# Two graph-attention layers: vectors landed as rows, fewer matmuls on zeros, and the way back's weights made in the first two steps

## What was changed

`w_att`, `a_gat` and `b_fc` land as five rows of 128 contiguous elements, one transpose turns them and VectorE copies them to columns; W_gat is loaded from the SyncE queue behind W_fc; b_att has a semaphore of its own. The matmuls on zeros ahead of the first transposes are 6 instead of 12. `second_weights` moves from behind preparation 1 to the end of step 1 on VectorE; the two matmuls that serve `take_weights` move on TensorE from ahead of step 1 to the end of step 2, and `take_weights` to the end of step 2.

```diff
@@ -50,7 +50,7 @@
 FLAG_PAIR = PAIRS - 3
 EARLY = 6
 PLAIN = 5
-WARM = 12
+WARM = 6
 
 
 SLOTS = 12
@@ -111,8 +111,9 @@
         fac, low, nlow = (sb(n, [P, TILES], F32) for n in ("fac", "low", "nlow"))
         eps, minus_half = sb("eps", [P, GROUP], F32), sb("minus_half", [P, GROUP], F32)
         minus1, one = sb("minus1", [P, 1], F32), sb("one", [P, 1], F32)
-        b_col, row_mean, b_att_sb = (sb(n, [P, 1], F32) for n in ("b_col", "row_mean", "b_att_sb"))
-        a_cols = sb("a_cols", [P, 4], F32)
+        row_mean, b_att_sb = sb("row_mean", [P, 1], F32), sb("b_att_sb", [P, 1], F32)
+        a_cols = sb("a_cols", [P, 5], F32)
+        b_col = a_cols[:, 4:5]
         dconst, w1sd, a_sum = sb("dconst", [P, 4], F32), sb("w1sd", [P, 4], F32), sb("a_sum", [P, 2], F32)
         linv1, var1, rstd1, shift1 = (sb(n, [P, GROUP], F32) for n in ("linv1", "var1", "rstd1", "shift1"))
         stats1, mv1 = sb("stats1", [P, GROUP, 6], F32), sb("mv1", [P, GROUP, 2], F32)
@@ -150,7 +151,8 @@
         w0, w1 = prep(22, 0, [D]), prep(22, 128, [D + 4])
         wcat, last_rep, bias_last, ones = (prep(22, n, [w]) for n, w in ((384, COLS), (640, P), (768, D), (896, P)))
         wT = prep(23, 0, [2 * D])
-        w_ps, wa_ps = banks[:, 0, 0:2 * D], banks[:, 1, 0:6]
+        a_rows = prep(19, 0, [D])[0:5, :]
+        w_ps, a_ps, wa_ps = banks[:, 0, 0:2 * D], banks[:, 1, 0:5], banks[:, 0, 2 * D:2 * D + 6]
 
         plan = pieces()
         first_of = [GROUP * k for k in range(STEPS + 1)]
@@ -179,6 +181,7 @@
             "ident_ready", "ident16_ready", "consts_ready", "pool_step", "warm_ready"))
         prep_step, w0_ready, w1sd_ready, w_made, back_ready, dconst_ready, w_turned, wT_ready, wa_done = (sem(n) for n in (
             "prep_step", "w0_ready", "w1sd_ready", "w_made", "back_ready", "dconst_ready", "w_turned", "wT_ready", "wa_done"))
+        a_turned, a_ready, b_att_landed = sem("a_turned"), sem("a_ready"), sem("b_att_landed")
         x_turned, xT_ready, h_ready, e_ready, e_held, g_ready, hi_ready, feat_ready = (sem(n) for n in (
             "x_turned", "xT_ready", "h_ready", "e_ready", "e_held", "g_ready", "hi_ready", "feat_ready"))
         converted, mask_turned, stored, stored_dve, grown_act, grown_dve, ring_used = (sem(n) for n in (
@@ -257,12 +260,10 @@
         @block.sync
         def _(sp):
             sp.dma_start(w0, w_fc).then_inc(w_landed, 16)
+            sp.dma_start(w1[:, 0:D], w_gat).then_inc(w_landed, 16)
             for g in range(4):
                 sp.dma_start(x_sb[:, 8 * g:8 * g + 8, :].rearrange("p (q b) f -> p q (b f)", b=2),
                              x_rows[:, 4 * g:4 * g + 4, :]).then_inc(x_landed[g], 16)
-                if g < 2:
-                    sp.dma_start(a_cols[:, g:g + 1], w_att.rearrange("(s d o) -> s d o", s=2, o=1)[g]
-                                 ).then_inc(a_landed, 16)
             for i, (k, t, s, freed) in enumerate(plan):
                 if freed:
                     sp.wait_ge(converted, freed)
@@ -364,11 +365,10 @@
 
         @block.scalar
         def _(act):
-            act.dma_start(w1[:, 0:D], w_gat).then_inc(w_landed, 16)
-            for s in range(2):
-                act.dma_start(a_cols[:, 2 + s:3 + s], a_gat.rearrange("(s d) o -> s d o", s=2)[s]).then_inc(a_landed, 16)
-            act.dma_start(b_col[:, :], b_fc.rearrange("(d o) -> d o", o=1)).then_inc(a_landed, 16)
-            act.dma_start(b_att_sb[:, :], b_att.to_broadcast([P, 1])).then_inc(a_landed, 16)
+            act.dma_start(a_rows[0:2, :], w_att.rearrange("(s d) -> s d", s=2)).then_inc(a_landed, 16)
+            act.dma_start(a_rows[2:4, :], a_gat.rearrange("(s d) o -> s (d o)", s=2)).then_inc(a_landed, 16)
+            act.dma_start(a_rows[4:5, :], b_fc.rearrange("(o d) -> o d", o=1)).then_inc(a_landed, 16)
+            act.dma_start(b_att_sb[:, :], b_att.to_broadcast([P, 1])).then_inc(b_att_landed, 16)
             act.wait_ge(consts_ready, 6)
             act.dma_start(bias_last[P - 1:P, :], b_fc.rearrange("(o d) -> o d", o=1)).then_inc(bias_landed, 16)
             act.wait_ge(warm_ready, 1)
@@ -581,21 +581,24 @@
                 link(nc.vector.tensor_reduce(row_mean[:, :], w0, AX.X, ALU.add))
                 dve.wait_ge(w_turned, 1)
                 nc.vector.tensor_copy(wT, w_ps).then_inc(wT_ready, 1)
+                dve.wait_ge(a_turned, 1)
+                nc.vector.tensor_copy(a_cols[:, :], a_ps).then_inc(a_ready, 1)
                 link(nc.vector.tensor_scalar(row_mean[:, :], row_mean[:, :], 1.0 / D, None, ALU.mult))
                 nc.vector.tensor_scalar(wcat[:, 0:D - 1], w0[:, 0:D - 1], row_mean[:, :], None, ALU.subtract)
                 nc.vector.memset(dconst[:, 2:4], 0.0)
-                dve.wait_ge(a_landed, 16 * 6)
                 dve.wait_ge(wa_done, 1)
                 nc.vector.tensor_copy(wcat[:, D - 1:D + 3], wa_ps[:, 0:4]).then_inc(w0_ready, 1)
                 nc.vector.tensor_copy(w1sd[:, 0:2], wa_ps[:, 2:4])
                 nc.vector.tensor_copy(dconst[:, 1:2], wa_ps[:, 5:6])
+                dve.wait_ge(b_att_landed, 16)
                 nc.vector.tensor_tensor(dconst[:, 0:1], wa_ps[:, 4:5], b_att_sb[:, :], ALU.add).then_inc(dconst_ready, 1)
 
             def second_weights():
                 dve.wait_ge(ident_ready, 1)
                 dve.wait_ge(dconst_ready, 1)
+                dve.wait_ge(a_ready, 1)
                 nc.vector.tensor_copy(last_rep, ident[:, P - 1:P].to_broadcast([P, P]))
-                link(nc.vector.tensor_scalar(w1sd[:, 2:4], w1sd[:, 0:2], b_col[:, :], None, ALU.mult))
+                link(nc.vector.tensor_scalar(w1sd[:, 2:4], w1sd[:, 0:2], b_col, None, ALU.mult))
                 nc.vector.tensor_copy(w1[:, D:D + 4], w1sd[:, :]).then_inc(w1sd_ready, 1)
 
             def take_weights():
@@ -771,8 +774,6 @@
             first_weights()
             for p in range(PREPS):
                 weigh(p)
-                if p == 1:
-                    second_weights()
                 if 2 <= p < 2 + GROUP:
                     convert(p - 2)
             for k in range(1, STEPS + 1):
@@ -799,6 +800,8 @@
                         widen(k - 1, n)
                     mask_part(0, 0, 0)
                 if k == 1:
+                    second_weights()
+                if k == 2:
                     take_weights()
                 if s == 1 and g >= 1:
                     sums_in(g - 1)
@@ -1000,12 +1003,14 @@
             pe.wait_ge(w_landed, 16 * 2)
             nc.tensor.transpose(w_ps[:, 0:D], w0, ident[:, :])
             nc.tensor.transpose(w_ps[:, D:2 * D], w1[:, 0:D], ident[:, :]).then_inc(w_turned, 1)
+            pe.wait_ge(a_landed, 16 * 3)
+            nc.tensor.transpose(a_ps, a_rows, ident[0:5, 0:5]).then_inc(a_turned, 1)
             turn_x(0)
             pe.wait_ge(wT_ready, 1)
-            pe.wait_ge(a_landed, 16 * 6)
+            pe.wait_ge(a_ready, 1)
             nc.tensor.matmul(wa_ps[:, 0:2], wT[:, 0:D], a_cols[:, 0:2], start=True, stop=True)
             nc.tensor.matmul(wa_ps[:, 2:4], wT[:, D:2 * D], a_cols[:, 2:4], start=True, stop=True)
-            nc.tensor.matmul(wa_ps[:, 4:6], b_col[:, :].to_broadcast([P, P]), a_cols[:, 0:2], start=True, stop=True
+            nc.tensor.matmul(wa_ps[:, 4:6], b_col.to_broadcast([P, P]), a_cols[:, 0:2], start=True, stop=True
                              ).then_inc(wa_done, 1)
             turn_x(1)
             pe.wait_ge(w0_ready, 1)
@@ -1016,10 +1021,6 @@
                     turn_x(p + 2)
                 if 3 <= p < 3 + GROUP:
                     turn_masks(p - 3)
-            pe.wait_ge(g_ready, PREPS)
-            pe.wait_ge(w1sd_ready, 1)
-            nc.tensor.matmul(h_ps[:, 0, 0, 0:D + 2], last_rep, w1[:, 0:D + 2], start=True, stop=True)
-            nc.tensor.matmul(h_ps[:, 0, 1, 0:4], ones, w1[:, D:D + 4], start=True, stop=True).then_inc(w_made, 1)
             for k in range(1, STEPS):
                 g, s = (k - 1) // QUARTERS, (k - 1) % QUARTERS
                 for i in half(k, 0):
@@ -1040,6 +1041,11 @@
                     spread_sources(4)
                 if s == 0 and g >= 1:
                     rows_back(g - 1)
+                if k == 2:
+                    pe.wait_ge(g_ready, PREPS)
+                    pe.wait_ge(w1sd_ready, 1)
+                    nc.tensor.matmul(h_ps[:, 0, 0, 0:D + 2], last_rep, w1[:, 0:D + 2], start=True, stop=True)
+                    nc.tensor.matmul(h_ps[:, 0, 1, 0:4], ones, w1[:, D:D + 4], start=True, stop=True).then_inc(w_made, 1)
             for n in range(4):
                 aggregate(STEPS - 1, n)
             pe.wait_ge(feats_ready, 1)
```

## What the kernel has to compute

```python
def _L0_gnn_ref(X, A, W_fc, b_fc, w_att, b_att):
    H = X @ W_fc + b_fc
    s_src, s_dst = H @ w_att[:d], H @ w_att[d:]
    scores = s_src[:, None] + s_dst[None, :] + b_att
    scores = jnp.where(A > 0, scores, NEG_INF)
    return jax.nn.softmax(scores, axis=1) @ H

def _L1_gnn_ref(x, adj, W, a):
    h = x @ W
    e = (h @ a[:D, 0])[:, None] + (h @ a[D:, 0])[None, :]
    e = jnp.where(e > 0, e, 0.01 * e)
    attention = jax.nn.softmax(jnp.where(adj > 0, e, MASK_VAL), axis=1)
    return jax.nn.elu(attention @ h)

x = _layernorm(x + _L0_gnn_ref(x, adj, W_fc, b_fc, w_att, b_att))
x = _layernorm(x + _L1_gnn_ref(x, adj, W, a))
```

## The kernel as it stood

| | |
|---|---|
| Median of 3 runs | 461.26 us |
| Profiled execution: its own time, its span | 460.12 us, 458.4 us |
| Busy in the span: TensorE, VectorE, ScalarE, GpSimd | 415.1, 342.7, 335.2, 109.9 us |
| Granted TensorE clock, 0 to 10, 10 to 30, 30 to 60, 60 to 100 us | 1.00, 0.87, 0.86, 1.00 |
| TensorE busy in 60 to 100 us | 38.40 of 40 us |
| First x tiles: transposed from, copied out by ScalarE (L381) | 6.04 us, 6.73 us for 0.59 us |
| First product with `wcat` (L884) starts | 10.39 us |
| Third block's logits (L389) | 15.91 us for 0.27 us |
| A conversion (L576) and a widening on VectorE (L639), mean | 697 ns and 704 ns |

### Its profile

How to read it: one execution, slowest core, us unless ns; L and a number is a source line. 1 busy time by engine, 2 the same in 40 slices (tenths; PEclk the granted TensorE clock), 3 DMA queues, 4 the chain that set the end, 5 groups by cost and what they waited for, 6 DMA issues and landing times.

```text
span 458.4 us, 5801 instructions
## 1 busy us (share of the span) xinstructions
PE 415.1 (91%) x1818; PEld 254.5 (56%) x1818; DVE 342.7 (75%) x621; ACT 335.2 (73%) x407; POOL 109.9 (24%) x147
## 2 busy tenths in 40 slices
PE   6869999999999998989999999999999999989920
PEld 3747787878778786754444444444444444434420
DVE  1797698979898896787687667667676788887563
ACT  2566788788888988588697877877878766675362
POOL 1440011202020210050330000000003876668122
PEclk9878999999999999999999999999999999999975
DMA  7999999999997979500000000000000000000002
GB/s 219 410 397 361 387 395 386 411 409 409 408 410 277 387 266 357 184 0 0 0 0 2 0 0 0 0 0 0 0 0 0 10 15 23 23 23 24 0 1 71
DMA packets 23901, 71.78 MB, mean 157 GB/s; under 512 B 3137, under 2 KB 7490, under 8 KB 23874
## 3 DMA queue, kind: packets, MB, share of 16 engines
q1 hardware_dynamic: 23152, 71.38, 40.9%
q10 hardware_dynamic: 722, 0.07, 0.1%
HBM read 69.34 MB, written 2.10 MB: 156 GB/s over the span
## 4 chain that ended last, share of the span: by engine, by line
PE 64%; DVE 13%; ACT 9%; POOL 5%; DMA 4%; issue 3%; ACTq 1%; DVEq 0%
PE banks L952 26%; PE banks L910 23%; PE banks L972 7%; PE banks L897 4%; DVE ring L714 4%; POOL y L332 3%; DVE mask L576 3%; DMA adj_sb<-in_adj 3%; ACT ring L445 2%; ACT ring L408 2%; ACT y L473 2%; ACT ring L476 2%; DMA b_att_sb<-in_L_gnn_b_att 1%; DVE stats L752 1%; PE banks L925 1%
## 5 line engine op out<-in xcount | busy, mean ns | idle before, releaser
L714 DVE SCALAR_TENSOR_TENSOR ring<-ring,store 128x1536 f32<-128x1536 f32 x96 | 150.7, 1578 | 50.1 <-ACT ring L445 49.3
L952 PE MATMUL banks<-ring,feats 128*128 128x512 f32 x320 | 138.1, 592 | 1.2 <-DVE ring L714 1.2
L910 PE MATMUL banks<-ring,feat 128*128 128x512 f32 x512 | 127.8, 402 | 6.2 <-ACT ring L408 6.2
L910 PEld LDWEIGHTS banks<-ring,feat 128*128 128x128 f32 x512 | 95.3, 191 | 26.6 <-issue 4.7
L445 ACT ACTIVATE ring<-grow_a,minus,fac 128x1536 f32<-128x1536 f32 x64 | 92.8, 1451 | 21.7 <-PE banks L952 21.5
L952 PEld LDWEIGHTS banks<-ring,feats 128*128 128x128 f32 x320 | 60.6, 190 | 76.7 <-issue 70.9
L972 PE MATMUL banks<-ring,feats 128*128 128x512 f32 x192 | 85.8, 596 | 2.8 <-DVE ring L714 2.3
L399 ACT COPY store<-banks 128x2048 uint16<-128x2048 uint16 x31 | 57.9, 1866 | 19.8 <-PE banks L897 19.8
L445 ACT ACTIVATE ring<-grow_b,minus,fac 128x1536 f32<-128x1536 f32 x32 | 52.9, 1679 | 18.7 <-PE banks L972 18.7
L408 ACT CAST ring<-store 128x1024 fp32r<-128x1024 uint8 x62 | 62.6, 1049 | 4.3 <-PE banks L910 2.1
L972 PEld LDWEIGHTS banks<-ring,feats 128*128 128x128 f32 x192 | 35.3, 190 | 48.8 <-issue 46.2
(11 more groups left out here) (123 smaller groups left out, 271.0 us busy)
## 6 DMA issues: line engine op xcount, KB each, us to landing
store<-in_adj SPq DMA_DIRECT2D x72, 512.0 KB, 7.6
adj_sb<-in_adj SPq DMA_DIRECT2D x56, 512.0 KB, 7.4
x_sb<-in_x SPq DMA_DIRECT2D x4, 512.0 KB, 7.0
out_x<-y SPq DMA_DIRECT2D x8, 256.0 KB, 2.2
store<-in_L_gnn_W ACTq DMA_DIRECT2D x1, 64.0 KB, 1.9
store<-in_L_gnn_W_fc SPq DMA_DIRECT2D x1, 64.0 KB, 2.3
a_cols<-in_L_gnn_a ACTq DMA_DIRECT2D x2, 0.5 KB, 4.7
a_cols<-in_L_gnn_w_att SPq DMA_DIRECT2D x2, 0.5 KB, 5.1
```

Of the source, the lines that this page charges most:

```text
L714: nc.vector.scalar_tensor_tensor(out=r, in0=r, scalar=1.0, in1=m, op0=ALU.add, op1=ALU.mult).then_inc(weights_ready, 1)
L910: last = nc.tensor.matmul(acc[:, g % 2, :], feat[:, 2 * q + b, part, :], ring1[:, n, b * GROUP * P:(b + 1) * GROUP * P], start=(q == 0 and ...
L952: ins = nc.tensor.matmul(acc_of(g), feats[:, u, :], ring[u][c][:, at_:at_ + BANK], start=isinstance(j, int) and j == 0, stop=last)
```

## Timing with the edit

Change in run time: +0.99%.

The changed kernel takes 465.36 us (median of 4 runs, 463.99 to 466.82) against 461.29 us before (4 runs, 459.27 to 461.98). The ratio is 1.0099, with a 95% interval of 1.006 to 1.0137: slower by 4.07 us. The profiled execution took 463.99 us with a span of 462.2 us, 3.8 us more than before.

A forecast was written before the change was run, and what follows sets the result against it. It took the wait for b_att to bound the opening and TensorE the first aggregation steps. Opening -3.7, stall +4.8 and clock +1.4 made +2.5 us, from a run between the median and 460.12: 462.8 us, range 458.8 to 465.8.

The forecast's parts named there:

- the stall: Step 2 into step 3: TensorE waits for VectorE's late take_weights and mask conversions; next aggregations near 49.8 instead of 45.05, 4.8 us lost.
- the opening: Start of the kernel: vectors landed as rows, freed VectorE and fewer matmuls on zeros together make it 3.7 us earlier.
- a fall of the clock: TensorE's aggregations after the stall: a second fall, likelier than not, costs up to 2.2 us; counted as 1.4.
- the first product with `wcat`: Opening, TensorE: with the vectors no longer holding anything, it starts near 8 us instead of 10.39, 2.3 us gained.
- 0.4 for the low clock: Opening: six matmuls on zeros end early and may leave the first products at the low clock; 0.4 us taken off.
- the landing of x: Opening: x still turned at 6.04 us and copied out by 7.32, as before the change.
- the freed VectorE: Second preparation: moving second_weights out frees VectorE from 15.55 to 17.97 us, of which 1.8 us counts.
- no slack: Steady stage: TensorE has no slack to take the stall back.
- a starting time of 460.3 us: Base of the sum: a run between the median and the profiled 460.12 us, to which +2.5 was added.

## Afterwards

### Why the prediction was right on the stall and wrong on the opening

**What was right: the stall.** The main cause of the slowdown is the new order of TensorE and VectorE in step 2. TensorE runs two small matmuls at the very end of that step, behind its group of 16 aggregation products; `take_weights`, the part of VectorE's program that reads their results, is reached earlier. VectorE idles 4.20 us for them, and only then takes the weights and converts the next masks, while TensorE stands still for 2.18 and 0.81 us. The prediction said that the third group of aggregations would lose 4.8 us by this and start near 49.8 us, on the time scale of the kernel before, without the opening's gain. It lost 4.48 us against the second group and started at 48.62, which is 49.53 on that scale. With this move alone, in the kernel before, the time was 466.61 us against 460.81 before, and the second and third groups stood 9.12 us apart, as in the changed kernel (9.11; before 4.63). With the changed kernel's two matmuls put at the head of step 2, and all else kept, it was 459.86 us and the groups 4.63 us apart: the 4.5 us and the low clock were both gone. That `take_weights` is too much work for that step is thereby ruled out.

**The clock.** The prediction counted 1.4 us for a fall of the clock behind the stall. It fell: the granted clock was 0.50 from 48 to 50 us, the third group took 4.91 us, and the fourth started 0.98 us later still. With the matmuls at the head of the step the third group took 3.92.

**What was wrong: the opening.** The prediction booked 3.7 us of gain there; the second group of aggregations started only 0.91 us earlier. The step that failed is the first product with `wcat`: forecast near 8 us, less 0.4 for the low clock, it started at 10.72, later than the 10.39 of before.

- The prediction kept the landing of x where it was, since x had been turned at 6.04 us. But the change reorders the loads: W_gat now stands ahead of x in SyncE's queue, and the four x loads follow without the loads of `w_att` between them. x was turned from 7.79 us, and the wait for the columns had become a wait for x. With the weights made as before and only the loads and the 6 matmuls on zeros changed, the first product started at 10.47 us, and the whole kernel took 460.82 against 460.81 us. With W_gat behind the first x load it was 8.82 us, and the kernel, with the two matmuls at the head of step 2, took 458.88 us. Of the 1.75 us by which x came later, 0.46 is its later issue (1.65 instead of 1.19 us); the rest is the load itself, 6.1 us from issue to landing instead of 4.8. With W_gat behind it, it took 3.8. What makes the load longer was not separated: the order of W_gat, or what else is under way. The Trainium skill, "DMA: Bandwidth & Descriptors" (Issuing engines are not separate DMA queues), has loads of different engines interleave on the same 16 DMA engines; that fits, but no run here took it apart.
- From the turning of x to the first product the prediction allowed 1.96 us and took 0.4 off its gain for the low clock; it was 2.93. The matmuls there ran at half speed: four transposes of x took 1.12 us instead of 0.66, and the first eight products 1.95 us, as eight of them did before where the granted clock was 0.50. The profile of the changed kernel grants 1.00 there, so that this rests on the durations alone. Whether the 6 matmuls on zeros are to blame stays open: with the 12 of before and only the weights' making moved, the first eight products took 1.95 us too, and no run changed that number alone.
- It gave the freed VectorE 1.8 us. From the first product to the first group took 23.13 us before and 22.25 after: 0.88 us. But with the new loads and the weights made as before it was 24.88, so that beside this run the freed VectorE, and the clock that stayed up, are worth 2.63. This term is not shown to be wrong. A part of it was taken back: the third block was weighted 1.98 us earlier, but then a conversion took 1.14 us instead of 0.68, and a 4-column operation 1.24 instead of 0.16, each overlapping a subtraction of features on GpSimd. The Trainium skill, "SBUF — State Buffer" (Who interferes with whom), tells of a port pair that VectorE, in its two-port modes, shares with GpSimd, and that blocks whoever comes second. By that, the short operation would end when GpSimd's does, and the trace agrees: it ended at 19.52 us, GpSimd's at 19.48.

**The sum.** -3.7 + 4.8 + 1.4 = +2.5 was predicted; the trace has -0.9 + 4.5 + 1.0 = +4.6 at the fourth group, and +3.8 at the end. The opening was 2.8 us too hopeful. Part of that was hidden by luck: stall and clock were booked 0.7 us too high together, and 0.75 us came back late in the kernel, where the prediction saw no slack for it. The sum was then added to a starting time of 460.3 us, below the median of 461.26, so the forecast of 462.8 lay only 1.5 us above the median where 4.07 us was measured. The time of 465.36 us is still inside the range of 458.8 to 465.8, near its end.

### What to carry to other kernels

A small producer put at the end of a busy engine's step makes its consumer wait for the whole step, and in a pipeline in which the consumer feeds that same engine the wait comes back as a stall of the bottleneck. Issue the producer ahead of the step's long work: here that made 459.86 us of 465.36, with the same work of the consumer. When loads are reordered, work out the landing of every one of them anew, above all of the one whose wait was second in line. Take a predicted difference from the median of the times, not from the profiled run.

### What was not expected of the hardware

- The same first x load of 512 KB, issued at 1.65 us behind W_gat, was waited for until 7.54, 7.79 and 8.35 us in three profiled executions, with the same opening code each time. From issue to landing it took 5.8, 6.1 and 6.7 us; issued at 1.19 us it took 4.8 and 4.9 with W_gat in the other queue, and 3.8 with W_gat behind it.
- Two halts of TensorE of 2.18 and 0.81 us, with 0.91 us of work between them, were followed by the low clock (granted 0.50 from 48 to 50 us): 16 matmuls took 4.91 us instead of 3.92.
- A 128x4 operation of VectorE took 1.24 us beside a 1.45 us GpSimd operation, 0.59 us beside another, and 0.16 to 0.17 us where GpSimd was idle.
